# Two recurrent-attention layers on one core: the first front and the last turn in orders of their own, and level 6 written to both partition halves

### What is the reference?

```python
xn = layernorm(x)
# layer 0: gated recurrence (2 heads of 64) and a top-2 mixture of 8 experts as its gate
z = layernorm(xn) * ln_g + ln_b
w = sigmoid(z @ Wx @ Ww + bw); k = z @ Wk; v = z @ Wv; r = sigmoid(z @ Wr)
state = (1 - w_t)[..., None] * state + k_t[..., None] * v_t[..., None, :]     # scan over 256 tokens
s = einsum('bhd,bhde->bhe', r_t, state) @ Wo
y_e = square(relu(xn @ w1[e])) @ w2[e]; m = sum of top-2 normalised router weights * y_e
x = x + s * silu(m)
xn = layernorm(x)
# layer 1: linear attention (16 heads of 8) and a channel-mixing FFN as its gate
q = relu(xn @ Wq.T + bq); k = relu(xn @ Wk.T + bk); v = xn @ Wv.T + bv
kv = sum_n k v; denom = max(q . sum_n k, 1e-6); ctx = q kv / denom
s = layernorm(ctx + xn) * gamma + beta
xr, xk = mixes of xn with the token before by mu_r, mu_k
f = sigmoid(xr @ W_r.T) * (square(relu(xk @ W_k.T)) @ W_v.T)
out = x + s * silu(f)
```

### Which lines change?

First front: `rd` is multiplied on VectorE, not GpSimd; ScalarE rounds `xnT_hi` and GpSimd makes `xnT_lo` earlier; TensorE waits for the layer 1 weights (`qkv_set`) only where it uses them; VectorE makes them ahead of the statistics of turn 1. Last turn: keys, values, sums and context get banks that are free by then (`own`), and come ahead of the FFN on TensorE, VectorE and ScalarE; lane 0 is normalised between the steps of lane 1; GpSimd takes the last reciprocal roots ahead of the gates; VectorE does lane 1's centring and residual. Level 6 of every turn: the odd tiles go to PSUM partitions 64 to 127, and ScalarE evicts each half by itself.

```diff
+LAST = {"c0": ["kv_lo", "kvm", "ctx_hi"], "c1": ["kv_hi", "ctx_lo"], "h": ["q", "ffn_r", "ffn_v"], "y": ["ffn_k"]}
+BEHIND = {"c0": "level6", "c1": "level7", "h": "y", "y": "xn1T"}
+for bank, names in LAST.items():
+    WHERE.update({f"last_{name}": (bank, WHERE[BEHIND[bank]][1] + n + 1) for n, name in enumerate(names)})
+def own(i, name):
+    last = isinstance(i, int) and i == TURNS - 1
+    return f"last_{name}" if last and f"last_{name}" in WHERE else name
...
 # tensor, level(): levels 5 and 6
+                            o = (j % 2) * HS if half == HS else t
-                            last = mm(ps[t:t + half, j * n:(j + 1) * n], kF[g][:, left], rF[g][:, :, right],
+                            last = mm(ps[o:o + half, j * n:(j + 1) * n], kF[g][:, left], rF[g][:, :, right],
...
 # tensor, start
-            pe.wait_ge(qkv_set, 3)
...
 # tensor, turn(i)
+                if i == 0:
+                    pe.wait_ge(qkv_set, 3)
+                tail_queries(i)
...
 # tensor, last turn
-            tail_start(TURNS - 1)
+            for g in both:
+                tail_keys_values(TURNS - 1, g)
+            tail_queries(TURNS - 1)
+            tail_sums(TURNS - 1)
+            tail_context(TURNS - 1)
             for g in both:
                 tail_ffn(TURNS - 1, g)
-            tail_sums(TURNS - 1)
-            tail_end(TURNS - 1)
+            tail_value_gate(TURNS - 1)
...
 # scalar, level_block()
-                    last = af(a[rows, :, t:t + half], ps[rows], ACT.Copy)
+                    if l < LEVELS - 1:
+                        last = af(a[rows, :, t:t + half], ps[rows], ACT.Copy)
+                if l == LEVELS - 1:
+                    into = a_diag[g][0:half, :, :, half:].rearrange("p (s c) h t -> p s c h t", c=CH)
+                    for c in range(CH):
+                        o = ps[c * HS:(c + 1) * HS].rearrange("p (s c h) t -> p s c h t", s=SEQ, c=CH)
+                        last = af(into[:, :, c], o[:, :, c], ACT.Copy)
...
 # scalar, first front: front_hi(0) between the routing and the decays, not behind front_r(0)
-            front_first(0)
+            front_first(0, high=True)
...
-            front_hi(0)
...
 # scalar, last turn
-            tail_start(TURNS - 1)
+            tail_rows(TURNS - 1)
+            for g in both:
+                tail_shift(TURNS - 1, g)
+                tail_kv(TURNS - 1, g)
             tail_q(TURNS - 1)
-            tail_kv(TURNS - 1)
             for g in both:
                 tail_ffn(TURNS - 1, g)
             tail_end(TURNS - 1)
-            for g in both:
-                tail_norm(TURNS - 1, g)
+            tail_norm(TURNS - 1, 0)
...
 # vector, first front
             front_route(0)
+            for g in both:
+                drained(dve, 0, g, "r")
+                drained(dve, 0, g, "decay")
+                tt(rd[g][:], r_sig[g][:], decay[g][:], ALU.mult).then_inc(done["rd"][g], 1)
...
             start_grow(0)
-            front_stats(1, both, front_step)
...
             stt(w_kv[:], ROW["bkv"][:], 1.0 / P, w_kv[:], ALU.mult, ALU.add).then_inc(qkv_set, 1)
+            front_stats(1, both, front_step)
...
 # vector, last turn
-            tail_x1(TURNS - 1)
-            tail_xn1(TURNS - 1)
+            tail_gate0(TURNS - 1)
+            tail_x1(TURNS - 1, 0)
+            tail_x1_moments(TURNS - 1, 0)
+            tail_x1(TURNS - 1, 1)
+            tail_xn1(TURNS - 1, 0)
+            tail_x1_moments(TURNS - 1, 1)
+            tail_xn1(TURNS - 1, 1)
             for g in both:
                 tail_shift(TURNS - 1, g)
             tail_kvm(TURNS - 1)
+            tail_ctx(TURNS - 1)
+            for g in both:
+                tail_sum(TURNS - 1, g)
             tail_f2(TURNS - 1)
-            tail_ctx(TURNS - 1)
-            for g in both:
-                tail_sum(TURNS - 1, g)
             for g in both:
                 tail_bias(TURNS - 1, g)
+            ready(dve, TURNS - 1, 1, "bias2")
+            for j in range(TILES):
+                last = ts(att[1][:, j, :], ysum[1][:, j, :], rs[1][:, j:j + 1], bias_y[1][:, j:j + 1],
+                          ALU.mult, ALU.add)
+            last.then_inc(done["centred"][1], 1)
             for g in both:
                 tail_out(TURNS - 1, g)
+            ready(dve, TURNS - 1, 1, "s2")
+            dve.wait_ge(stored[1], 16 * TURNS)
+            tt(o_out[1][:], s2[1][:], x1[1][:], ALU.add).then_inc(done["out"][1], 1)
...
 # gpsimd, first front
+            front_lo(0)
             front_root(0)
             front_rk(0)
-            front_r(0)
-            front_lo(0)
...
 # gpsimd, last turn
-            tail_gate1(TURNS - 1)
-            for g in both:
-                tail_rstd2(TURNS - 1, g)
-            for g in both:
-                add_residual(TURNS - 1, g)
+            for g in both:
+                tail_rstd2(TURNS - 1, g)
+            tail_gate1(TURNS - 1)
+            add_residual(TURNS - 1, 0)
```

More of the change, by code:

```diff
@@ L396, in product @@
             def product(i, g, name, weight, moving):
+                name = own(i, name)
                 writable(pe, i, g, name)
@@ L499, in kv_sums @@
             def kv_sums(i, g):
-                writable(pe, i, g, "kvm")
-                drained(pe, i, g, "kv_lo")
-                drained(pe, i, g, "kv_hi")
+                name = own(i, "kvm")
+                writable(pe, i, g, name)
+                drained(pe, i, g, own(i, "kv_lo"))
+                drained(pe, i, g, own(i, "kv_hi"))
                 for s in range(SEQ):
@@ L506, in kv_sums @@
                         j = s * CH + c
-                        last = mm(at("kvm", g)[:, s * 256:s * 256 + P + 1], k_tok[g][:, j, :],
+                        last = mm(at(name, g)[:, s * 256:s * 256 + P + 1], k_tok[g][:, j, :],
                                   v_tok[g][:, j, :], start=(c == 0), stop=(c == CH - 1))
-                fills(last, g, "kvm")
+                fills(last, g, name)
             def context(i, g, name, tiles):
+                name = own(i, name)
                 writable(pe, i, g, name)
-                drained(pe, i, g, "q")
-                drained(pe, i, g, "kvm")
+                drained(pe, i, g, own(i, "q"))
+                drained(pe, i, g, own(i, "kvm"))
                 for m, j in enumerate(tiles):
@@ L575, in tail_turned, with tail_queries, tail_keys_values @@
                     transposes(i, g, "xn1T", xn1[g])
-            def tail_start(i):
+            def tail_queries(i):
                 for g in both:
                     ready(pe, i, g, "xn1T")
-                    writable(pe, i, g, "q")
-                    fills(mm(at("q", g)[:], w_q[:], xn1T[g][:, :, 1:], start=True, stop=True), g, "q")
-                for g in both:
[L583 to L589, removed]
+                    product(i, g, "q", w_q[:], xn1T[g][:, :, 1:])
+            def tail_keys_values(i, g):
+                for name, tiles in ((own(i, "kv_lo"), (0, 1)), (own(i, "kv_hi"), (2, 3))):
+                    ready(pe, i, g, "xn1T")
+                    writable(pe, i, g, name)
+                    for m, j in enumerate(tiles):
+                        c = 1 + (j % CH) * P
+                        last = mm(at(name, g)[:, m * 256:(m + 1) * 256], xn1T[g][:, j // CH, c:c + P], w_kv[:],
+                                  start=True, stop=True)
+                    fills(last, g, name)
             def tail_ffn(i, g):
@@ L600, in tail_sums, with tail_value_gate @@
                     kv_sums(i, g)
-            def tail_end(i):
+            def tail_value_gate(i):
                 for g in both:
@@ L605, in tail_end, with tail_context @@
                     token_product(i, g, "ffn_v", ksq[g], WT["fWvT"][:], range(TILES), P)
+            def tail_context(i):
                 for g in both:
@@ L630, in turn @@
                 front_values(i + 1)
-                tail_start(i)
+                if i == 0:
+                    pe.wait_ge(qkv_set, 3)
+                tail_queries(i)
+                for g in both:
+                    tail_keys_values(i, g)
                 for g in both:
@@ L637, in turn @@
                 front_level(i + 1)
-                tail_end(i)
+                tail_value_gate(i)
+                tail_context(i)
             turn(0)
@@ L701, in front_norm, with front_first @@
                 last.then_inc(done["zn"][g], 1)
-            def front_first(i):
+            def front_first(i, high=False):
                 for g in both:
@@ L709, in front_first @@
                     drains(af(probsT[:, g, :], at("route", g)[:, 0:P], ACT.Sigmoid, bias=WT["pad_bias"][:]), g, "route")
+                if high:
+                    front_hi(i)
                 for g in both:
@@ L764, in main, with now, tail_rows, tail_shift @@
                        ).then_inc(done["sig0"][g], 1)
-            def tail_start(i):
+            def now(g):
+                return at("xn1T", g)[:].rearrange("p (s t) -> p s t", s=SEQ)
+            def tail_rows(i):
                 for g in both:
```

(76 more changed lines are left out.)

1 line of the change is left out of this document (added).

### Where does the old version spend its time?

The page is one execution under the profiler, slowest core; times in us unless marked ns, Lnnn a source line. Parts: engine busy times, 40 slices in busy tenths (PEclk is TensorE's granted clock), DMA queues, the critical chain, the costliest instruction groups (busy, mean ns, idle before and its releaser), DMA issues. The chain is left out here.

```text
span 619.3 us, 17200 instructions
## 1 busy us (share of the span) xinstructions
PE 558.4 (90%) x6186; PEld 464.0 (75%) x6186; DVE 492.6 (80%) x1452; ACT 399.3 (64%) x830; POOL 351.5 (57%) x365
## 2 busy tenths in 40 slices
PE   4769999999989999999989999899999999899680
PEld 3458967788678977799678977789677887689470
DVE  5777398987889798987889788877989877786745
ACT  5626767566947868567856769369675769447252
POOL 4775156852597346962587446954568525864205
PEclk9969999999999999999999999999999999999795
DMA  8054014412153032522144031420244210540101
GB/s 252 10 182 122 1 35 137 105 39 74 31 168 108 2 101 75 146 58 63 42 146 130 1 103 50 139 89 18 86 137 107 36 49 23 162 115 2 34 0 34
DMA packets 47487, 49.66 MB, mean 80 GB/s; under 512 B 5952, under 2 KB 30528, under 8 KB 47296
## 3 DMA queue, kind: packets, MB, share of 16 engines
q1 hardware_dynamic: 47424, 48.75, 27.7%
HBM read 44.27 MB, written 4.46 MB: 79 GB/s over the span
## 5 line engine op out<-in xcount | busy, mean ns | idle before, releaser
L668 ACT ACTIVATE act_sq<-u 128x512 f32<-128x512 f32 x128 | 76.1, 624 | 107.0 <-DVE u L916 81.1
L477 PEld LDWEIGHTS bank_y<-late,act_sq 128*128 128x128 f32 x1024 | 124.1, 191 | 5.3
L1233 POOL TENSOR_TENSOR kF<-kF,tot 128x256 f32<-128x256 f32 x96 | 92.1, 980 | 60.5 <-PE bank_c L454 33.2
L477 PE MATMUL bank_y<-late,act_sq 128*128 128x128 f32 x1024 | 124.5, 275 | 0.0
L907 DVE TENSOR_TENSOR rF<-rF,tot 128x512 f32<-128x512 f32 x96 | 86.5, 934 | 16.4 <-PE bank_c L454 12.2
L916 DVE SCALAR_TENSOR_TENSOR u<-bank_h,cw_b 128x512 f32<-128x512 f32 x128 | 83.5, 682 | 18.9 <-PE bank_h L470 18.5
L1203 POOL TENSOR_TENSOR rs<-ve,minus_half 128x4 f32<-128x4 f32 x32 | 32.6, 1018 | 54.3 <-DVE ve L875 53.5
L468 PE MATMUL bank_h<-xnT_hi,w_hi 128*128 128x512 f32 x128 | 59.0, 461 | 3.7 <-DVE att L1079 2.6
L1304 POOL TENSOR_TENSOR o_out<-att,x 128x512 f32<-128x512 f32 x16 | 20.8, 1300 | 64.3 <-DVE att L1101 64.3
L469 PE MATMUL bank_h<-xnT_hi,w_lo 128*128 128x512 f32 x128 | 51.3, 400 | 0.0
L470 PE MATMUL bank_h<-xnT_lo,w_hi 128*128 128x512 f32 x128 | 51.2, 400 | 0.0
(11 more groups left out here) (160 smaller groups left out, 1356.8 us busy)
## 6 DMA issues: line engine op xcount, KB each, us to landing
cw_b<-cw_rows SPq DMA_DIRECT2D x128, 256.0 KB, 4.4
x_in<-x SPq DMA_DIRECT2D x16, 256.0 KB, 3.2
x_res<-x SPq DMA_DIRECT2D x16, 256.0 KB, 3.2
out<-o_out SPq DMA_DIRECT2D x16, 256.0 KB, 2.2
late<-in_late SPq DMA_DIRECT2D x1, 1024.0 KB, 8.7
cw_rows<-rootT SPq DMA_DIRECT2D x64, 4.0 KB, 1.4
vw<-in_w SPq DMA_DIRECT2D x1, 512.0 KB, 7.2
early<-in_early SPq DMA_DIRECT2D x1, 483.5 KB, 6.5
```

Of the source, the lines that this page charges most:

```text
L477: last = mm(at("moe", g)[:, j * P:(j + 1) * P], act_sq[g][:, j * P:(j + 1) * P], w2[:, e, :], start=(e == 0 and j == 0), stop=(e == E - 1) ...
L668: af(act_sq[g][:], u[g][:], ACT.Square).then_inc(done["act_sq"][g], 1)
L1233: tt(left, left, pairs(g, l)[:, :, 1:2].to_broadcast([P, G // (2 * half), half]), ALU.mult).then_inc(done["kF_level"][g], 1)
```

### What were the times without the change?

| | us |
|---|---|
| median of 3 runs (lowest, highest) | 619.93 (619.06, 620.98) |
| the profiled execution's own time | 621.18 |
| its span in the trace | 619.3 |

### What did the forecast say?

The prediction took the waiting start, the eight turns that TensorE fills and the last turn's unoverlapped tail to bound the kernel. It summed 619.9 - 5 (level 6) - 4 (start) - 8 (tail) = 603 us, range 598 to 609.

### Did it help?

Faster: a run takes 0.68% less time than it did.

The changed kernel takes 616.16 us (median of 5 runs, 615.15 to 617.2) where the kernel before takes 619.93: ratio 0.9932, 95% interval 0.9917 to 0.9946, that is 4.2 us faster (3.3 to 5.1). The profiled execution took 617.2 us; its span is 615.4 us, at a mean granted clock of 0.974.

A forecast was written before the change was run, and what follows sets the result against it.

The forecast's parts named there:

- 5 from level 6: Eight turns: alternate matmuls side by side make TensorE 7.0 us shorter, 5 us counted; ScalarE's extra eviction off the path.
- 4 from the first front: Start: wait for the attention weights lifted, first expert's VectorE step near 35.7 instead of 39.59, 4 us gained.
- 8 from the last turn: Tail: VectorE's first context step 5 us sooner, GpSimd's gate off the chain; together 8 us at full granted clock.
- The prediction's slower side: Slower kernel, chance 0.01: ScalarE paces turns, 16 evictions cost 6 us, halves don't overlap, FFN eats tail's gain; about 622 us.
- Its own terms, 5 and 2.5 and 0.6 less 1.1 us: Tail: context 5 us sooner; GpSimd's 2.5 us gate off chain; residual 0.7 instead of 1.26; VectorE's centring costs 1.1 us.

### Why was the prediction wrong?

The prediction was 603 us, 17 us faster: 5 from level 6, 4 from the first front, 8 from the last turn. The kernel took 616.16, ratio 0.9932, 4.2 us faster. Timed one by one against the kernel before, level 6 alone was 2.9 us slower, the front alone 1.3 us faster and the reordered last turn alone 5.5 us faster. They sum to 3.9 us faster, so the parts add up, and the largest miss is level 6, 7.9 of the 13 us.

**Main cause: level 6 made the turns longer.** A turn is timed from ScalarE's sigmoid of the experts' result to the same point one turn later. The step said that TensorE fills the turns, that its level 6 gets shorter by the 7 us that level 5 shows, and that ScalarE's second eviction is off the path. The first half was exact: 15.7 us of matmuls became 8.8. The second failed. ScalarE is busy 64% of the span, but from the squares of expert 5 to those of expert 7 it has no gap, and it had the last squares ready only 0.3 us before TensorE came for them (the squares are ScalarE's step between an expert's two products on TensorE). The change took 0.87 us a turn from TensorE and put 0.64 us on that stretch of ScalarE, and most turns went from 70.70 to 71.20 us. Three kernels bracket it. With TensorE's two halves and both evictions, turns of 71.18 us. With TensorE as before and two evictions from one half, 0.11 us more on ScalarE, 70.72, and the time that of before (ratio 1.0002). With the two halves and only one eviction, 70.15, 5.2 us faster; even there 0.3 of TensorE's 0.87 us are lost, because VectorE, which empties the bank ahead of the last expert, comes no sooner. Undoing level 6 in the changed kernel brought 614.31 us, 0.9892 of before. The prediction's slower side did name ScalarE as the pacer, and gave it 6 us and too small a chance; a busy TensorE in a stretch of 24 us was read as proof that nothing else could pace it, though the profile models the ends of its matmuls.

The Trainium skill, page TensorEngine Tiling (Array Packing), section PSUM Bottleneck, says that tiling speeds up TensorE but not the eviction of PSUM. The trace agrees: level 6's matmuls fell from 15.7 to 8.8 us in all, and its evictions rose from 1.08 to 1.57 us a turn.

**The last turn: the first half nearly held, the second didn't.** The step said that the context comes 5 us sooner, and that behind it another 3 us go, because GpSimd's gates leave the chain. (Its own terms, 5 and 2.5 and 0.6 less 1.1 us, make 7 and not the 8 that it put down.) The context came 3.8 us sooner in the trace. TensorE idled 2.65 us for lane 1's normalised rows (584.93), and did the keys and values at a granted clock of half, 5.93 us for both lanes, where I had counted on the full clock earlier. From the context to the end nothing was gained, 19.6 us against 19.4. The gates left the chain, and the scale and bias of lane 1's centring came 1.5 us sooner (8.05 us behind the context's first step against 9.5). But the gates then ran beside VectorE's new centring, which took 3.05 us for work that takes 1.11 alone, ahead of both lanes' last products. I had counted it at 1.1. With the gates cut to one column it did take 1.11 us, and the end came only 0.9 us sooner, because VectorE then waited for ScalarE's half of the centring. By the times the last turn alone is worth 5.5 us (3.8 to 7.1), in the trace of one execution 3.9.

The Trainium skill, page SBUF — State Buffer, section "SBUF: two separate sides", says that VectorE in a two-port mode, or with two SBUF inputs beside a GpSimd instruction that reads SBUF, and GpSimd take a shared port pair as an exclusive lock for the whole instruction. The trace agrees: the centring's first two instructions took 1.3 us each and ended 0.09 us behind one of the two gates each, the other two 0.33 us; in all 3.05 us beside 2.49 us of gates, 1.11 us without them. No trace names the mode that the centring ran in. And VectorE's add of `beta` takes 1.63 us instead of 0.69 beside GpSimd's residual, before and after.

**The first front: the wait was lifted, and a broadcast and the clock took over.** The step said that the first expert's VectorE step comes at 35.7 us instead of 39.59, and that the 4 us stay. It came at 36.38, and at 35.07 to 35.72 in four other traces with this front, so its time was forecast rightly. But the 4 us didn't stay. Two kernels that differ in the front only, one trace each, show where they went. At the first expert's first VectorE step the changed front is 4.5 us ahead (35.07 against 39.52). At the next step it is 3.3 ahead, because that step waits 1.75 us for the routing weights' broadcast. The profile of before couldn't show this as a wait, since the broadcast was issued at 29.35 us and hidden by the late start; in the changed kernel it was issued 3.1 us later. At the first expert's products on TensorE the front is 2.6 us ahead. Behind them it is 1.0 ahead (43.25 against 44.22), since they took 3.62 us at a granted clock of half instead of 1.95 at full. All five traces with the changed front have these products at 2.97 us or more, all six without it at 1.95. The front alone measured 1.3 us faster (0.3 to 2.2). That the half clock comes from TensorE's idle time ahead of these products wasn't tested. Taking the routing's square root ahead of the lower half of the inputs timed 2.7 us better than the front alone, but not by a shorter first turn in its trace, and why stays open.

**What the two traces alone would have told wrongly.** The trace of before has a turn of 73.0 us, 2.3 too long, by a stop of 1.87 us in TensorE's stream and smaller ones; the trace after has no such turn. That would pass for a gain of the change, and it hides what level 6 costs: 0.5 us in each of seven turns. Other traces, with parts of the change or with four harmless waits a turn, have such turns too, of 1.0 to 2.3 us extra, at other places, and the runs of before spread over 4 us. What sets them wasn't found.

### What carries over to other kernels?

Before an engine at 90% is made faster, measure how far behind it the next chain ends in each turn (here 0.3 us, at an engine busy 64%), and count what the change adds to that chain. A wait lifted at the start of a kernel is worth only the distance to the next late arrival, so list all the inputs of the step that is to move, the DMA ones first. GpSimd work that has left the chain still costs if it then runs beside VectorE work on SBUF. And read more than one execution: here one trace of each kernel misjudged both the turns and the front.

### What did the runs show of the hardware?

- Column halves: 128 float32 matmul instructions with 64 output partitions each took 15.7 us when all wrote partitions 0 to 63 and 8.8 us when they alternated halves.
- ScalarE's evictions: four of 64x256 took 1.19 us when all read the same partitions (less than four times the 0.37 us of one) and 1.57 us when they alternated between partitions 0 to 63 and 64 to 127. The eight copies of 32x256 that step through the four quarters took 3.38 us at 0.41 us each. So successive instructions overlapped by about 0.1 us on the same partitions and not at all on changing ones.
- TensorE's instruction stream stopped for 0.3 to 1.9 us, nearly always ahead of or inside rows of 32-column matmuls and once (1.56 us) ahead of 128-column ones. With four more waits a turn the places and lengths were others.
